# Bias tiles on VectorE, z as rounded parts, and step lists that mix units in the first and last bodies of a fused four-layer graph network

**Profiler page.** One profiled execution on the slowest core, in us unless ns is written; L12 is line 12 of the kernel. 1 busy time (PEld: TensorE's weight loads), 2 busy tenths in 40 slices (PEclk: granted clock), 3 DMA queues, 4 the chain that ended last, 5 costly groups with the idle time before them and its releaser, 6 DMA issues.

```text
span 1442.5 us, 25636 instructions
## 1 busy us (share of the span) xinstructions
PE 1386.7 (96%) x8824; PEld 1221.0 (85%) x8824; DVE 1128.8 (78%) x3539; ACT 964.9 (67%) x2013; POOL 281.8 (20%) x477
## 2 busy tenths in 40 slices
PE   7899999999999999999999999999999998867987
PEld 6798998999998989899999989898989997754465
DVE  4558787878788887878787878878787878886777
ACT  4556676666767676767666676767676765646778
POOL 0111210212121212121121212121212112200067
PEclk9999999999999999999999999999999999888999
DMA  3000010101010000001010101010000100054424
GB/s 112 16 8 9 8 38 1 45 1 45 1 38 8 30 15 23 23 8 38 1 45 1 45 1 45 1 35 11 30 16 8 38 1 30 1 204 148 161 93 153
DMA packets 29885, 55.41 MB, mean 38 GB/s; under 512 B 3386, under 2 KB 4676, under 8 KB 29636
## 3 DMA queue, kind: packets, MB, share of 16 engines
q1 hardware_dynamic: 29764, 53.84, 10.9%
HBM read 28.66 MB, written 25.17 MB: 37 GB/s over the span
## 4 chain that ended last, share of the span: by engine, by line
PE 87%; DVE 9%; ACT 2%; issue 1%; POOL 1%; DMA 0%; DVEq 0%; SPq 0%; POOLq 0%; ACTq 0%
PE G L781 31%; PE F L671 12%; PE F L682 8%; PE F L856 4%; PE F L772 3%; PE F L742 2%; PE F L640 2%; PE F L659 2%; PE F L765 2%; PE F L702 2%; PE F L709 2%; PE F L692 2%; PE F L686 2%; PE F L759 2%; DVE x L1110 2%; PE F L718 1%
## 5 line engine op out<-in xcount | busy, mean ns | idle before, releaser
L933 ACT ACTIVATE G<-G,gbias 128x512 f32<-128x512 f32 (+2 forms) x448 | 239.9, 535 | 152.0 <-PE G L781 148.6
L781 PE MATMUL G<-XW,wih 128*128 128x256 f32 (+2 forms) x1584 | 300.3, 328 | 4.7 <-DVE XW L1239 2.8
L781 PEld LDWEIGHTS G<-XW,wih 128*128 128x128 f32 x1584 | 240.7, 190 | 31.6 <-DVE XW L1239 7.5
L781 PE MATMUL G<-hs,whh 128*128 128x256 f32 (+2 forms) x1152 | 204.2, 312 | 0.3 <-DVE hs L1244 0.2
L671 PE MATMUL F<-y2T,w 128*128 128x512 f32 x768 | 192.6, 401 | 3.0 <-DVE y2T L1122 3.0
L781 PEld LDWEIGHTS G<-hs,whh 128*128 128x128 f32 x1152 | 172.1, 188 | 9.2 <-DVE hs L1244 0.4
L566 POOL TENSOR_TENSOR XW<-H,XW 128x256 fp32r<-128x256 f32 (+1 forms) x112 | 95.6, 871 | 387.9 <-ACT XW L941 387.9
L671 PEld LDWEIGHTS F<-y2T,w 128*128 128x128 f32 x768 | 142.3, 190 | 32.7 <-DVE wg L1074 2.6
L547 POOL TENSOR_TENSOR lnve<-lnmv,eps 128x4 f32<-128x4 f32 x96 | 19.1, 199 | 616.6 <-DVE lnmv L1104 616.6
L1216 DVE SCALAR_TENSOR_TENSOR gact<-G,gact 128x512 f32<-128x512 f32 (+2 forms) x96 | 47.3, 493 | 103.7 <-ACT gact L933 103.6
L946 ACT ACTIVATE tanhc<-cell 128x512 f32<-128x512 f32 (+2 forms) x176 | 90.0, 511 | 50.8 <-DVE cell L1213 26.7
(11 more groups left out here) (181 smaller groups left out, 2809.0 us busy)
## 6 DMA issues: line engine op xcount, KB each, us to landing
xin<-in_x SPq DMA_DIRECT2D x32, 256.0 KB, 2.6
x_dram<-x SPq DMA_DIRECT2D x32, 256.0 KB, 2.0
hpre_dram<-E SPq DMA_DIRECT2D x32, 256.0 KB, 2.0
X<-hpre_dram SPq DMA_DIRECT2D x8, 1024.0 KB, 9.7
X<-x_dram SPq DMA_DIRECT2D x8, 1024.0 KB, 5.5
out_rows<-fin SPq DMA_DIRECT2D x32, 256.0 KB, 2.0
AGG<-in_l_wihT SPq DMA_DIRECT2D x1, 1024.0 KB, 7.3
AGG<-in_l_whhT SPq DMA_DIRECT2D x1, 768.0 KB, 7.5
```

The source lines that it names most:

```text
L781: i = mm(o, weights[:, a, g * D:(g + 1) * D], data[d], start=first and (a, d) == PASSES[0], stop=last and (a, d) == PASSES[-1], skip_group ...
L933: act.activation(gact[:, 0:width] if g == GATE_G else G[:, g, 0:width], G[:, g, 0:width], ACT.Tanh, bias=gbias[:, p - 1, g:g + 1], scale=1 ...
```

**Old kernel.**

| | us |
|---|---|
| time, median of 3 (1439.16 to 1442.21) | 1439.38 |
| profiled execution, its own time | 1444.35 |
| its span | 1442.5 |
| PE busy | 1386.7 (96%) |
| PE weight loads busy | 1221.0 (85%) |
| DVE (VectorE) busy | 1128.8 (78%) |
| ACT (ScalarE) busy | 964.9 (67%) |
| POOL (GpSimd) busy | 281.8 (20%) |

**Reference program.**

```python
# L0: weighting = adj * adj
h = relu(W @ (x @ W1));  h = relu(W @ (h @ W2));  o = W @ (h @ W3)        # W = adj*adj
x = layernorm(x + o)
# L1: two graph products with biases, then LSTMs over windows of 1 to 4 nodes
h = relu(adj @ (x @ Wg0 + bg0));  h = relu(adj @ (h @ Wg1 + bg1))
for p in 1..4:  h[last of each window of p] = lstm_p(windows of h)
x = layernorm(x + h)
# L2: graph attention (softmax over masked leaky-relu scores), x = layernorm(x + att)
# L3: A_hat @ x, two dense layers with batch norms over all graphs, x = layernorm(x + out)
```

**Modification.** Four things. (1) In gh and gx the matmul that added the bias term is gone. The term of gh (row sums of adj times bg0) is kept as a tile, and VectorE takes max(product, -term) into h1, which is relu(product + term) - term; the rest of it, and the term of gx, are one tile that VectorE adds in PSUM ahead of the relu. The tiles are made once, by small matmuls in body 0, and the eight small DMAs that built bias rows are gone. (2) z is written as a high part by ScalarE and a low part by VectorE, the squared adjacency is split too, and oz is three rounded passes in place of one full-precision matmul. (3) `ORDER` is another permutation. (4) Bodies 0 to 2 and bodies 15 to 17 are lists of their own, in which steps of neighbouring bodies mix; bank numbers are counted along the whole plan.

```diff
 ORDER = [
-    ("stats2", 0), ("ax", 0), ("gates", 0), ("ax", 1), ("hout", 0), ("tanhc", 0), ("stats2", 1), ("h1", 0),
...
+    ("ax", 0), ("gates", 0), ("ax", 1), ("hout", 0), ("tanhc", 0), ("h1", 0), ("gates", 1), ("tanhc", 1),
+    ("rest", 0), ("hout", 1), ("rest", 1), ("h1", 1), ("stats2", 0), ("ah1", 0), ("stats2", 1), ("gates", 2),
+    ("norm2", 0), ("tanhc", 2), ("hout", 2), ("h2a", 0), ("inputs", 3), ("s1", 0), ("norm2", 1), ("x2T", 0),
...
+FIRST = [
+    ("ax", 0, 0), ("ax", 1, 0), ("h1", 0, 0), ("h1", 1, 0), ("ah1", 0, 0), ("h2a", 0, 0), ("h2b", 0, 0),
+    ("ah1", 1, 0), ("z", 0, 0), ("h2a", 1, 0), ("h2b", 1, 0), ("oz", 0, 0), ("stats1", 0, 0), ("z", 1, 0),
+    ("norm1", 0, 0), ("oz", 1, 0), ("gax", 0, 0), ("stats1", 1, 0), ("gh", 0, 0), ("norm1", 1, 0), ("ax", 0, 1),
+    ("gah", 0, 0), ("gax", 1, 0), ("ax", 1, 1), ("gh", 1, 0), ("gx", 0, 0), ("h1", 0, 1), ("gah", 1, 0),
+    ("gates", 0, 1), ("gx", 1, 0), ("tanhc", 0, 1), ("hout", 0, 1), ("h1", 1, 1), ("ah1", 0, 1), ("gates", 1, 1),
+    ("tanhc", 1, 1), ("rest", 0, 1), ("hout", 1, 1), ("rest", 1, 1), ("h2a", 0, 1), ("gates", 2, 1), ("hout", 2, 1),
+    ("tanhc", 2, 1), ("h2b", 0, 1), ("inputs", 3, 1), ("gates", 3, 1), ("ah1", 1, 1), ("tanhc", 3, 1),
+    ("rest", 3, 1), ("hout", 3, 1), ("z", 0, 1), ("gates", 4, 1), ("hout", 4, 1), ("tanhc", 4, 1), ("h2a", 1, 1),
...
+LAST = [
+    ("gates", 0, 15), ("ax", 0, 15), ("hout", 0, 15), ("tanhc", 0, 15), ("ax", 1, 15), ("rest", 0, 15),
+    ("stats2", 0, 15), ("gates", 1, 15), ("h1", 0, 15), ("hout", 1, 15), ("tanhc", 1, 15), ("h1", 1, 15),
+    ("ah1", 0, 15), ("norm2", 0, 15), ("gates", 2, 15), ("rest", 1, 15), ("stats2", 1, 15), ("s1", 0, 15),
...
+    ("gx", 1, 15), ("backT", 0, 15), ("backT", 1, 15), ("gates", 0, 16), ("stats2", 0, 16), ("tanhc", 0, 16),
+    ("hout", 0, 16), ("gates", 1, 16), ("tanhc", 1, 16), ("norm2", 0, 16), ("hout", 1, 16), ("rest", 0, 16),
+    ("stat", 0, 15), ("rest", 1, 16), ("stats2", 1, 16), ("gates", 2, 16), ("s1", 0, 16), ("tanhc", 2, 16),
+    ("hout", 2, 16), ("stat", 1, 15), ("x2T", 0, 16), ("inputs", 3, 16), ("gates", 3, 16), ("tanhc", 3, 16),
...
+    ("backT", 1, 16), ("stats2", 0, 17), ("stats2", 1, 17), ("norm2", 0, 17), ("stat", 1, 16), ("norm2", 1, 17),
+    ("x2T", 0, 17), ("s1", 0, 17), ("s2", 0, 17), ("lrelu", 0, 17), ("x2T", 1, 17), ("wh", 0, 17),
+    ("rowmax", 0, 17), ("s1", 1, 17), ("s2", 1, 17), ("expo", 0, 17), ("lrelu", 1, 17), ("rowmax", 1, 17),
...
-SCALAR_MOVES = {("h1", 0), ("h1", 1), ("z", 0), ("gax", 0), ("gh", 0), ("x2T", 0),
+SCALAR_MOVES = {("h1", 0), ("h1", 1), ("gax", 0), ("x2T", 0),
...
+PLAN = [(step, h, t) for step, h, t in FIRST]
+PLAN += [(step, h, t) for t in range(FIRST_BODIES, LAST_BODY) for step, h in ORDER if active(step, t)]
+PLAN += [(step, h, t) for step, h, t in LAST]
+
+FILL_LIST = [(step, h, j, t) for step, h, t in PLAN if step in FILLS for j in range(FILLS[step])]
...
+FILL_NUMBER = {f: i // NBANK + 1 for i, f in enumerate(FILL_LIST)}
+FILL_BEFORE = {f: FILL_LIST[i - NBANK] if i >= NBANK else None for i, f in enumerate(FILL_LIST)}
...
-            sp.wait_ge(setup_dve, SETUP_STEPS)
-            sp.wait_ge(setup_pool, MEMSETS)
-            for k in range(4):
-                sp.dma_start(rs4[k:k + 1, 0, :].bitcast(fp32), rs_hl[:, k // 2, :].bitcast(fp32))\
-                  .then_inc(rows_built, 16)
-                sp.dma_start(bg4[k:k + 1, :, :].bitcast(fp32), bg_hl[:, :, k % 2, :].bitcast(fp32))\
-                  .then_inc(rows_built, 16)
...
+            def bias_rows():
+
+                pe.wait_ge(setup_dve, SETUP_STEPS - 2)
+                pe.wait_ge(loaded_second, 16 * len(SECOND_LOADS))
+                mm(G[0:1, 0, 2 * D:3 * D], rs_col, AT[:], start=True, stop=True)
+                mm(G[0:1, 0, 3 * D:4 * D], bg0_col, wg1_raw, start=True, stop=True).then_inc(setup_pe, 1)
+
+            def bias_tiles():
+
+                pe.wait_ge(setup_dve, SETUP_STEPS - 1)
+                mm(G[:, 1, D:2 * D], rs, bg[:, 0, :], start=True, stop=True)
+                mm(G[:, 2, D:2 * D], wgb, ars, start=True, stop=False)
+                mm(G[:, 2, D:2 * D], bg[:, 1, :], rs, start=False, stop=True).then_inc(setup_pe, 1)
+
...
                 if step == "oz":
                     pe.wait_ge(ready["z"], n + 1)
-                    mm(per_batch(fill(step, h, t)), A2T[:], z[:, h], start=True, stop=True)\
-                        .then_inc(full(step, h), 1)
+                    o = per_batch(fill(step, h, t))
+                    for a, d in PASSES:
+                        i = mm(o, A2_parts[:, a, :], gah_parts(h)[d], start=(a == d), stop=(a, d) == PASSES[-1])
+                    i.then_inc(full(step, h, t), 1)
...
                 if step == "gh":
                     pe.wait_ge(ready["gyT"], n + 1)
                     o = per_batch(fill(step, h, t))
-                    if isinstance(t, int) and t == 0:
-                        pe.wait_ge(rows_built, 16 * 4 * 2)
-                    mm(o, rs4[:, 0, :], bg4[:, 0:1, :].to_broadcast([128, BH, D]), start=True, stop=False,
-                       skip_group_check=True)
                     for b in range(BH):
-                        i = mm(o[:, b, :], yT[:, h, b, :], wg0[:], start=False, stop=(b == BH - 1),
-                               skip_group_check=True)
-                    i.then_inc(full(step, h), 1)
+                        i = mm(o[:, b, :], yT[:, h, b, :], wg0[:], start=True, stop=True)
+                    i.then_inc(full(step, h, t), 1)
                 if step == "gah":
...
                 if step == "gx":
                     pe.wait_ge(ready["gy2T"], n + 1)
                     o = per_batch(fill(step, h, t))
-                    mm(o, bg4[:, 1, :], rs4[:].to_broadcast([128, BH, N]), start=True, stop=False)
-                    if isinstance(t, int) and t == 0:
+                    if t == 0:
                         pe.wait_ge(split_lo, 3)
                     for a, d in PASSES:
-                        i = mm(o, wg1[:, a, :], gah_parts(h)[d], start=False, stop=(a, d) == PASSES[-1])
-                    i.then_inc(full(step, h), 1)
...
+                if step == "z":
+                    take(step, h, t, gah_parts(h)[HI], "z_hi")
                 if step == "gah":
                     take(step, h, t, gah_parts(h)[HI], "gy2T_hi")
                 if step == "agg":
                     act.wait_ge(setup_dve, SETUP_STEPS)
                     take(step, h, t, agg_parts(h, n)[HI], "agg_hi")
                 if step == "gx":
-                    take(step, h, t, xl[:, HI, BH * h:BH * h + BH, :], "xl_hi", ACT.Relu)
+                    act.wait_ge(ready["gx_shifted"], n + 1)
+                    act.activation(xl[:, HI, BH * h:BH * h + BH, :], per_batch(bank_of(step, h, t)), ACT.Relu)\
...
+            V.tensor_copy(A2_parts[:, HI, :], A2T[:]).then_inc(a2_hi, 1)
+            dve.wait_ge(a2_hi, 1)
+            V.tensor_tensor(A2_parts[:, LO, :], A2T[:], A2_parts[:, HI, :].bitcast(fp32), ALU.subtract)
...
-                if step in ("gah", "agg"):
-                    name = "gy2T" if step == "gah" else "agg"
-                    hi, lo = gah_parts(h) if step == "gah" else agg_parts(h, n)
+                if step in ("z", "gah", "agg"):
+                    name = {"z": "z", "gah": "gy2T", "agg": "agg"}[step]
+                    hi, lo = agg_parts(h, n) if step == "agg" else gah_parts(h)
                     dve.wait_ge(ready[name + "_hi"], n + 1)
-                    V.tensor_tensor(lo, per_batch(bank_of(step, h)), hi.bitcast(fp32), ALU.subtract)\
+                    V.tensor_tensor(lo, per_batch(bank_of(step, h, t)), hi.bitcast(fp32), ALU.subtract)\
                         .then_inc(ready[name], 1)
+                if step == "gh":
+                    wait_filled(dve, step, h, t)
+                    V.tensor_tensor(h1[:, h, :, 0:D], per_batch(bank_of(step, h, t)),
+                                    floor0[:].to_broadcast([128, BH, D]), ALU.max).then_inc(ready["gh1"], 1)
                 if step == "gx":
+                    o = per_batch(bank_of(step, h, t))
+                    wait_filled(dve, step, h, t)
+                    V.tensor_tensor(o, o, shift1[:].to_broadcast([128, BH, N]), ALU.add)\
+                        .then_inc(ready["gx_shifted"], 1)
                     part = xl[:, :, BH * h:BH * h + BH, :]
                     dve.wait_ge(ready["xl_hi"], n + 1)
-                    V.scalar_tensor_tensor(part[:, LO].rearrange("p b n -> p (b n)"), bank_of(step, h), 0.0,
+                    V.scalar_tensor_tensor(part[:, LO].rearrange("p b n -> p (b n)"), bank_of(step, h, t), 0.0,
...
+                    if t == 0 and (step, h) == ("h2b", 0):
+                        dve.wait_ge(setup_pe, 5)
+                        V.tensor_copy(ars, G[0:1, 0, 2 * D:3 * D])
+                        chain(V.tensor_copy(wgb, G[0:1, 0, 3 * D:4 * D]))
+                    if t == 0 and (step, h) == ("h2b", 1):
+                        dve.wait_ge(setup_pe, 6)
```

(102 more changed lines are left out.)

182 lines of the change are left out of this document (113 added, 69 removed), and 5 rows, old and new, of tables (LAST, ORDER).

**Effect.** New time over old: 0.9888, so faster.

| | before | after |
|---|---|---|
| time, median | 1439.27 us (1437.87 to 1442.21) | 1424.24 us (1423.09 to 1425.71) |
| ratio, 95% interval | | 0.9888 (0.9874 to 0.9903) |
| profiled execution, its own time | 1444.35 | 1425.38 |
| its span | 1442.5 | 1423.6 |
| PE / DVE / ACT busy | 1386.7 / 1128.8 / 964.9 | 1364.3 / 1199.2 / 941.7 |

The kernel is 1.1% faster, by 15 to 16 us; the forecast was 27. The two profiled executions lie 19 us apart; the one of before is 5 us above its own median.

What follows compares the result with a forecast made beforehand. The matmul engine was taken to bound the steady bodies, with VectorE at 88% still not the bound. From 1439.4 us, 26 for products and 4 for both ends came off and 3 of waits went on: 1412 us, range 1399 to 1431.

Steps and rivals of the forecast that it cites:

- The bias products: Steady units: removing two bias matmuls in gh and two in gx saves 0.93 to 1.74 us per unit.
- the gain of all products: Bias removal plus rounded oz: 1.25 to 2.06 us per unit, 20 to 33 over 16 units; 26 taken.
- a turn between operand formats: In gh and gx, part of the 0.44 and 0.43 us per bias product likely falls to the next matmul.
- 80 us per unit: Steady bodies: unit length read from VectorE's 22 xl passes in 880 us, two per unit.
- z from rounded parts: oz product: one full-precision matmul, 0.86 us, becomes three rounded passes, about 0.70; saves 0.32 us per unit.
- 3 us of waits: Steady bodies: charge for new matmul waits, as the xl path is 0.7 us longer and two banks are held longer.
- the way to lose: Steady units: VectorE's in-order waits add about 2 us of matmul wait per unit, about 1445 us; slower given 0.08.
- the start and the end together: First and last bodies: the new order gains 4 us for both ends.
- The dependent chain of the last units: Between 1200 and 1330 us: 30.6 us of matmul idle that a new order can shift but not shorten much.

**Why the prediction had the direction and little more than half of the gain.**

The forecast was 1412 us, 27 below the kernel before; 1424.2 us were measured, inside the range of 1399 to 1431, a gain of 15 to 16 us (ratio 0.9888, 0.9874 to 0.9903).

**The main cause.** The kernel is faster because 1.25 us of matmuls went out of each unit of 78 us (8 graphs, the span from one unit's first matmul to the next one's), and because the step order and the lists of the first and last bodies were made anew with it. The first is not enough: with the new operations in the old order the kernel took 1475.1 us, 2.4% more than before, with 3.1 us of matmul waits per unit. The second is worth little alone: with only the new order and lists it took 1435.1 us, ratio 0.9964. Together they give the steady period of 76.93 us against 77.96, a saving of 1.03 us per unit or 11.4 us over the 11 steady units, and a stretch from unit 14 to the final loops that is 6.8 us shorter.

**The bias products: right mechanism, wrong size.** The prediction took them out at 0.93 to 1.74 us per unit, the upper bound from their busy time (0.44 us each), and put the gain of all products in the middle, at 26 us. In the chain of work that ended last a bias product has 0.23 us, and the spacing of the matmul stream gives 1.25 us for all that went out, which is the lower bound of the sum, 20 us over 16 units. The prediction suspected that part of the 0.44 is a turn between operand formats that then falls to the next matmul. That the product's price is smaller was right and should have moved the number; a turn that costs time is not seen. The record of a bias product starts some 0.08 us early and its modelled end overlaps the next matmul, and these two make up the difference. A smaller misreading is the period: 22 passes in 880 us were taken for 80 us per unit, where the first matmuls of the units are 77.96 us apart.

**z from rounded parts: right.** 0.32 us per unit were forecast. With z back in full precision the period was 77.29 us, 0.36 more, and the kernel took 1430.5 us, ratio 0.9927 against 0.9888.

**VectorE: the load was judged rightly, its order was not followed.** The prediction said that VectorE at 88% would not bound and charged 3 us of waits. It is busy 817 of 920 us, 89%, and steady waits rose by 0.2 us per unit, some 2.5 us in 11 units. But these waits are there without the added passes too: with the old operations in the new order the period is also 0.2 us longer than the old order's, and the recorded wait for y2T (a low part that VectorE writes in layer 0) is 4.8 us there and 5.3 us in the kernel after, between 210 and 1120 us. With the same passes in the old order the waits are 3.1 us per unit, and the prediction had named about 2 us per unit as the way to lose. What makes the difference is the place in the in-order queue: in the old order the pass that adds the bias tile to gx (the product that feeds the LSTMs) stands behind the two backT passes (which add the LSTM results back) and right ahead of the LSTM gates. With that one pass left out, in the old order, waits fell from 3.1 to 1.15 us per unit and the time from 1475.1 to 1445.4 us. The new order puts gx of half 0 earlier and sets only one backT pass ahead of the last shift. The page "Perfetto Trace Analysis" of the Trainium skill (Tensor Engine Instruction) calls VectorE's execution queue a strict FIFO. The trace of the new operations in the old order agrees: the finished product waits 0.9 us for VectorE behind the two passes.

**The first bodies: missed.** The prediction took the start and the end together at 4 us and did not look at what the tiles do to the start. The new lists with the old operations bring the start of unit 3 from 201.7 to 196.0 us; with the tiles it stands at 200.8. In body 0 VectorE idles 4.29 us for the matmuls that make the bias tiles, with 5 us of weight splits queued behind that wait. The matmul engine then idles 3.9 us for VectorE, and soon after it its granted clock is at half for 6.8 us. With the splits ahead of the tile wait the matmul engine's wait is 1.4 us, the clock stays full, unit 3 starts at 196.7 us and the kernel takes 1420.0 us, ratio 0.9848. So the start gave 0.9 us in place of the 5 that it gives with the splits first.

**The last bodies: missed the other way.** The dependent chain of the last units was said to be hard to shorten. With the steady order in place of the mixed last list the kernel took 1436.8 us, ratio 0.9965 against 0.9888: the list is worth 11 us. Half of it is 5.5 us less idle time from unit 14 to the final loops, the other half 5.4 us less busy time for the same matmuls, at a granted clock of 0.96 against 0.91. Against the kernel before, the stretch from unit 14 to the final loops fell from 255.3 to 248.5 us. The matmul saving does not show in it: with the old operations under the same lists it took 248.0 us. The likely reason, which no run isolates, is that there the engine waits for dependences (it idles 28.9 of the 248.5 us), so that shorter products lengthen the waits.

**Where the 27 us went.** By the traces: the steady units gave 11.4 us, the start 0.9 and the end 6.8, 19 together, where the timed runs give 15 to 16. The difference is the profiled execution of before, 5 us above its median; which stretch it lies in is open. Executions of one kernel differ with the granted clock: of 13 timed ones of the kernel before, the fastest took 1438.5 us at a mean clock of 0.986 and the slowest 1443.6 us at 0.980. Against the forecast, 6 of the 26 us for products were never there, some 6 more fall in the five units at the start and end where they do not show, and about 4 were lost to the tile wait, while the end gave 6.8 us where start and end together were put at 4. That the total stayed well inside the range owes something to these misses going opposite ways. How much of the earlier start under the new lists comes from the first list and how much from the order was not run.

**What to carry to other kernels.**

A product's price is its length in the chain of work that ended last, or the spacing of the matmul stream, not its busy time divided by its count. When work moves from a full engine to one with room, look at the queue position that it takes there: two passes of 0.69 us cost 1.9 us of the matmul engine's time per unit in one order, while in the other all waits together are 0.3 us, with VectorE 84% busy in the first and 89% in the second. A setup wait belongs behind the queued work that does not need it; here swapping them gave 4 us for nothing, and part of that came with the matmul clock, which fell to half after the longer wait.

**What the runs showed of the hardware.**

Going from full-precision to rounded matmuls cost nothing that the stream shows. Here is a bias product of the kernel before between two groups of full-precision ones (start, length, what):

```profile
655.28 1.05 PE L765 MATMUL F<-AHT,x 128*128 128x128 f32 x8
656.09 0.48 PE L699 MATMUL F<-bg,rs 128*128 128x512 f32 x1
656.41 1.05 PE L702 MATMUL F<-wg,yT 128*128 128x128 f32 x8
```

The eighth full-precision instruction starts at 656.06, seven spacings after the first. The bias product is recorded only 0.03 us behind it, and the next matmul starts 0.32 us later. Together that is the 0.345 us that the two spacings of 0.112 and 0.233 give.

The granted clock of the matmul engine fell to half after it had waited, and its times went with it. It stood at half for 6.8 us after a wait of 3.9 us in body 0, and not at all there with a wait of 1.4 us; from unit 14 to the final loops the same matmul instructions were busy 225.0 us at a mean granted clock of 0.91 and 219.6 us at 0.96.

And two halves of a change can be worth +2.4% and -0.4% apart and -1.1% together, so a part of this gain could not be priced by running it alone against the kernel before.
